# Issuing the second group of first loads from ScalarE's queue instead of SyncE's

### What is the reference?

```python
# layernorm(x) is the query, ctx_1024 is key and value; B, S, D = 4, 512, 256; H, DH = 16, 16
q = (layernorm(x) @ W_q).reshape(b, s, H, 2 * DH).transpose(0, 2, 1, 3)
k = (ctx @ W_k).reshape(b, s, H, 2 * DH).transpose(0, 2, 1, 3)
v = (ctx @ W_v).reshape(b, s, H, DH).transpose(0, 2, 1, 3)
s1 = einsum('bhqd,bhkd->bhqk', q1, k1) * SCALE + attn_mask
s2 = einsum('bhqd,bhkd->bhqk', q2, k2) * SCALE + attn_mask
attn = softmax(s1) - lam * softmax(s2)
out = rmsnorm(einsum('bhqk,bhkd->bhqd', attn, v)) * rms_scale * (1.0 - LAMBDA_INIT)
x = x + out.transpose(0, 2, 1, 3).reshape(b, s, H * DH) @ W_o
```

### What does the change do?

The three loads of `rest_in` are taken out of SyncE's stream, where they stood between the first mask and the first packs, and are put into ScalarE's stream, after its wait for W_k and W_q and ahead of its copy that reorders W_k. Sizes, targets and semaphore are the same.

```diff
-                load_x(slice(0, TOK_TILES), S["x_in"])
+                sp.dma_start(x_res[:, 0:TOK_TILES, :], A["x"].rearrange("b (q p) d -> p (b q) d", p=P)[:, 0:TOK_TILES, :]).then_inc(S["x_in"], 16)
                 load_ctx(0)
                 load_weights(((raw_w[:, 0], "W_k"), (raw_w[:, 1], "W_q")), S["w_in"])
 
                 sp.wait_ge(S["w_in"], 32)
                 load_mask(0, 0)
-                load_x(slice(TOK_TILES, ALL_TILES), S["rest_in"])
-                load_weights(((wv, "W_v"), (wo, "W_o")), S["rest_in"])
                 pack(0, 0)
                 pack(0, 1)
                 load_mask(0, 1)
...
+                def load_rest():
+                    act.dma_start(x_res[:, TOK_TILES:ALL_TILES, :], A["x"].rearrange("b (q p) d -> p (b q) d", p=P)[:, TOK_TILES:ALL_TILES, :]
+                                  ).then_inc(S["rest_in"], 16)
+                    for w, name in ((wv, "W_v"), (wo, "W_o")):
+                        act.dma_start(w[:, :, :], A["L0_xattn_" + name].rearrange("(k p) n -> p k n", p=P)).then_inc(S["rest_in"], 16)
+
                 act.wait_ge(S["dve_setup"], 1)
                 root(slice(0, TOK_TILES))
                 for n, (kind, i) in enumerate(START):
                     if (kind, i) == ("qk", 0):
                         act.wait_ge(S["w_in"], 32)
+                        load_rest()
                         act.copy(*by_maps(0)).then_inc(S["wk_ready"], 1)
                     copy_product(kind, i, 0, START_BANKS[n])
```

More of the change, by code:

```diff
@@ L227, in pack @@
                                      ).then_inc(S[f"packed{i % 2}"], 16)
-                def load_x(tiles, signal):
-                    sp.dma_start(x_res[:, tiles, :], A["x"].rearrange("b (q p) d -> p (b q) d", p=P)[:, tiles, :]).then_inc(signal, 16)
                 def load_weights(names, signal):
```

### What does the profiler show before the change?

How to read it: one execution, slowest core, us unless ns; L and a number is a source line. 1 busy time by engine, 2 the same in 40 slices (tenths; PEclk the granted TensorE clock), 3 DMA queues, 4 the chain that set the end, 5 groups by cost and what they waited for, 6 DMA issues and landing times. The chain is left out here.

```text
span 1501.9 us, 19767 instructions
## 1 busy us (share of the span) xinstructions
PE 1277.7 (85%) x6081; PEld 697.0 (46%) x6082; DVE 1092.7 (73%) x2494; ACT 868.5 (58%) x1876; POOL 345.9 (23%) x234
## 2 busy tenths in 40 slices
PE   4888888888888877599999958989899999999953
PEld 2344444444544444466999822346224623453332
DVE  5999989998999999541222247653887588757898
ACT  3999989999999999323111106532554156416621
POOL 2212100220022000012000056810771077008500
PEclk8999979997999899769999969999999999999976
DMA  7678843683478342276655450110011001100100
GB/s 224 190 222 228 209 132 128 175 225 107 146 190 210 113 137 89 93 262 207 205 165 184 137 188 2 29 29 14 1 29 29 28 0 28 28 14 1 29 1 28
DMA packets 105728, 167.37 MB, mean 111 GB/s; under 512 B 8872, under 2 KB 63224, under 8 KB 104368
## 3 DMA queue, kind: packets, MB, share of 16 engines
q1 hardware_dynamic: 100352, 158.67, 35.5%
q0 software_dynamic: 1984, 4.72, 1.0%
q10 hardware_dynamic: 3312, 3.02, 0.6%
HBM read 130.74 MB, written 10.47 MB: 94 GB/s over the span
## 5 line engine op out<-in xcount | busy, mean ns | idle before, releaser
L456 ACT ACTIVATE a_prob<-a_prob,a_neg_max 128x512 f32<-128x512 f32 x512 | 368.3, 728 | 19.9 <-DVE a_neg_max L578 19.0
L578 DVE CUSTOM_DVE_ANT_0 a_prob<-a_bank,a_mask 128x512 f32<-128x512 f32 x512 | 332.1, 675 | 2.1 <-PE a_bank L350 2.1
L350 PE MATMUL a_bank<-a_k_packed,a_q_packed 96*128 96x512 bf16 x512 | 189.8, 406 | 85.2 <-DVE a_neg_max L578 68.4
L596 DVE SCALAR_TENSOR_TENSOR a_attn<-a_prob,a_coef 128x512 f32<-128x512 f32 x256 | 198.3, 775 | 16.4 <-PE a_bank L350 12.5
L1736 ACT ACTIVATE c_prob<-c_prob 128x1024 f32<-128x1024 f32 x128 | 135.0, 1056 | 122.2 <-DVE c_prob L1862 121.5
L1862 DVE TENSOR_SCALAR c_prob<-c_scores 128x1024 f32<-128x1024 f32 x128 | 153.5, 1211 | 55.1 <-PE c_scores L1435 53.6
L359 PE MATMUL a_bank<-ident,a_attn 128*128 128x128 f32 x1024 | 167.3, 288 | 7.1 <-ACT a_attnT L464 5.8
L359 PEld LDWEIGHTS a_bank<-ident,a_attn 128*128 128x128 f32 x1024 | 126.6, 147 | 99.4 <-issue 58.0
L1382 POOL TENSOR_TENSOR c_key_sum<-c_key_sum,c_prob 128x1024 f32<-128x1024 f32 x64 | 151.9, 2374 | 8.8 <-POOL c_key_sum L1382 4.0
L1435 PE MATMUL c_scores<-c_qT,kT 64*128 64x512 f32 x512 | 136.7, 644 | 18.1 <-DVE c_prob L1862 13.9
L464 ACT COPY a_attnT<-a_bank 128x512 f32<-128x512 f32 x256 | 148.7, 582 | 5.5 <-PE a_bank L359 5.1
(11 more groups left out here) (287 smaller groups left out, 1783.7 us busy)
## 6 DMA issues: line engine op xcount, KB each, us to landing
a_mask<-in_mask_Bx16xSxS_ff_dram SPq DMA_DIRECT2D x64, 1024.0 KB, 5.4
b_w<-in_L_ffn_W_dram SPq DMA_DIRECT2D x24, 1024.0 KB, 4.9
a_k_packed<-a_part SPq DMA_DIRECT2D x96, 128.0 KB, 5.4
a_q_packed<-a_part SPq DMA_DIRECT2D x96, 128.0 KB, 5.7
b_w_all<-in_L_ffn_W_dram SPq DMA_DIRECT2D x8, 1024.0 KB, 12.5
c_recip_b<-c_recip_d SPq DMA_DIRECT2D x14, 512.0 KB, 5.6
x_sorted<-zeros SPq DMA_DIRECT2D x24, 128.0 KB, 5.5
b_x_slots<-x_sorted SPq DMA_DIRECT2D x24, 128.0 KB, 2.9
```

The source lines that it names most:

```text
L350: pe.matmul(score_ps[n % 4][:, :], q_packed[:, hm, q * P:(q + 1) * P], k_packed[:, hm, :], start=True, stop=True).then_inc(S["scores"], 1)
L456: act.activation(tile, tile, ACT.Exp, bias=neg_max[:, h % 2, q, m:m + 1], scale=-1.0, accum_out=row_sum[:, h % 2, m, q:q + 1]).then_inc(S[ ...
L578: dve.tensor_tensor_reduce(prob[:, h % 2, q, m, :], score_ps[(u * MAPS + m) % 4][:, :], mask[:, h % 2, q, :], -1.0, 3.0e38, ALU.add, ALU.m ...
L596: dve.scalar_tensor_tensor(out=attn[:, h % 2, q, :], in0=prob[:, h % 2, q, 1, :], scalar=coef[:, h % 2, q:q + 1], in1=prob[:, h % 2, q, 0, ...
```

### What were the times without the change?

| | before |
|---|---|
| median of 3 runs | 1502.83 us |
| lowest, highest | 1498.61, 1502.96 us |
| profiled execution, its own time | 1503.66 us |
| its span | 1501.9 us |
| mean granted TensorE clock | 0.923 |
| PE, DVE, ACT, POOL busy | 1277.7, 1092.7, 868.5, 345.9 us |
| x of batches 1 to 3: KB, issue to landing | 1536.0 KB, 9.6 us |
| W_v, W_o: KB, issue to landing | 256.0 KB each, 9.8 and 8.5 us |

### What was predicted before the run?

The prediction took batch 0's serial chain from ScalarE's W_k copy to the first scores as the bound: 1502.8 + 3 = about 1505.5 us, forecast as 1505 us, 8 times in 10 between 1500.5 and 1508.5 us.

### Faster or slower?

The edit hardly moved the run time (+0.31%).

| | before | after |
|---|---|---|
| median of 19 runs | 1502.83 us | 1506.94 us |
| lowest, highest | 1498.61, 1505.25 us | 1502.64, 1511.79 us |
| profiled execution, its own time | 1503.66 us | 1503.10 us |
| its span, mean granted TensorE clock | 1501.9 us, 0.923 | 1501.4 us, 0.932 |
| first score matmul in the profiled execution | 31.51 us | 35.48 us |

The ratio of all runs is 1.0031, 95% interval 1.0021 to 1.0041, so the change costs 0.0031 x 1502.83 = 4.7 us (3.2 to 6.2). This ratio, by which totals are compared throughout, is not the quotient of the two medians, which lie 4.1 us apart. The profiled execution of after is among the shortest of its 19 runs, so its span says nothing on the difference. What a single trace does show well is the order and the distances in the first 36 us.

The account below looks back on a forecast made before the run.

Parts of the forecast that it names:

- taking the loads off SyncE's queue buys nothing: Batch 0 preparation: SyncE's three issues end at 17.47 us, first pack goes at 21.47 us, so emptying its queue gains nothing.
- what ScalarE loses there is lost to the whole kernel: Start of batch 0: products, parts, packs and scores all come about 3 us later, and nothing behind takes it back.
- the issues cost 3 us: ScalarE ahead of the W_k copy: three issues, 1.5 us at least, about 4 us with queue waits; 3 us taken between.
- Less than 0.3%: Whole kernel: change within 0.3%, chance 0.74; slower by over 0.3% 0.19, faster by over 0.3% 0.07.
- The slower end that the prediction named: New queue shares DMA engines with first mask; 2.4 us waits double, ScalarE loses 6.4 us, giving 1509 us; no own chance.
- the loads' readers have room: Statistics that waited for the loads until 24.80 us: loads land about when they did, and scores are later too.

### Why was the prediction right in its mechanism and short in size?

**The main cause.** The change costs 4.7 us (ratio 1.0031, 1.0021 to 1.0041) because ScalarE spends 4.37 us on issuing three loads ahead of its copy of W_k, and that copy is the first link of a chain in which everything waits: k and q products, parts, twelve packs, scores. In the traces the copy starts 4.49 us later and the first score matmul 3.97 us later (35.48 against 31.51 us); the 0.7 us between that and 4.7 us lie within the interval of the total, 3.2 to 6.2 us. Two further kernels settle it from both sides. With the loads left in ScalarE's queue but issued right behind the copy, the ratio is 1.000 (0.9988 to 1.0012). With the loads put back in SyncE's queue and only the copy delayed by 3.93 us, it is 1.0026 (1.0015 to 1.0037). The granted TensorE clock is no rival: its median is 0.928 over the 19 runs with the change and 0.928 over the 27 runs of the kernel before that were taken beside the experiments.

**That taking the loads off SyncE's queue buys nothing: right.** SyncE had been done with them at 17.47 us and idle until the first part was ready at 21.47 us; its packs took 3.94 us for six before and 3.93 us after. The room made in its queue was in a stretch that ended with a wait for something else. The kernel with the loads issued behind the copy tests it: SyncE is rid of them there too, ScalarE pays nothing, and the whole is no faster than before (1.000, 0.9988 to 1.0012).

The Trainium skill, page "DMA: Bandwidth & Descriptors", section "Issuing engines are not separate DMA queues", says that transfers started by different engines run on the same 16 DMA engines, and that issuing from several saves only the sequencer's time to start them, usually small beside the transfer. These traces agree with the first half as far as they go: the last of the three loads landed at 24.75 us from the other queue, and the wait for it had ended at 24.80 us before. The second half does not hold here: the three issues took 4.37 us, beside 7.9 to 10.4 us from issue to landing, and they were charged to an engine that had work waiting behind them.

**That what ScalarE loses there is lost to the whole kernel: right, but for about half a microsecond.** A delay of 19.44 us, made with ten extra copies, lengthened the whole kernel by 19.5 us (15.6 to 23.5, four runs). The start is a stretch for which all the rest waits, and nothing in the 1500 us behind it gives time back that could be told from this interval. The prediction held that nothing takes it back; within the start a small part did come back: the shift was 4.49 us at the copy, 4.21 us at the first pack and 3.97 us at the scores.

**That the issues cost 3 us: too little, and this is the step that failed.** The prediction took a middle between 1.5 us (three issues without a wait) and about 4 us (as they had been on SyncE), allowing that a fresh queue might hold them up less. It held them up slightly more: 4.37 us in all, against 4.03 us from first start to last end on SyncE. The issue of W_v behind x took 3.20 us on ScalarE against 2.29 us on SyncE, that of W_o 0.63 against 1.15 us. The forecast of 3 us lies just below the measured interval, 3.2 to 6.2 us. The sum was also rounded down twice: 1502.8 + 3 is 1505.8 us, written as 1505.5 and then forecast as 1505. The range, 1500.5 to 1508.5 us, held the median of 1506.94 us, but it was wide enough to hold no change as well, so that speaks little for the 3 us. Less than 0.3%, to which the prediction gave a chance of 0.74, was missed by the measured ratio of 1.0031, though its interval reaches on both sides of that line.

**What the 4.37 us are.** With W_v and W_o issued first and x last, the three issues took 0.47, 0.48 and 0.49 us, 1.51 us in all; so the long one is a wait of the issue that comes behind the 1536 KB of x in the same queue. What it waits for is not shown. It is not the end of x's transfer: that landed at 13.11 + 10.2 = 23.3 us, and the issue of W_v was over at 16.83 us. Nor is a large load ahead enough by itself, since x took 0.51 us behind the 1024 KB mask on SyncE. Why it was longer on ScalarE (3.07 and 3.20 us in two kernels, with SyncE's mask in the other queue) than on SyncE (2.25 to 2.46 us in three) was not tried. The slower end that the prediction named, in which the mask doubles the waits inside the last two issues from 2.4 us and ScalarE loses 6.4 us, did not happen: those waits, counted against the 0.47 us of the first issue, were 2.9 us.

**That the loads' readers have room: right.** Before, VectorE's statistics over x of the other batches waited 1.06 us for the loads, until 24.80 us; after, they start at 27.56 us behind VectorE's own work.

### What carries over to other kernels?

A DMA is issued on some engine's time, and before loads are moved to an engine to free a queue, its next instruction has to be looked at: here it headed the critical chain and the issues were paid nearly in full (4.37 us of issuing, 3.97 us at the first scores), while SyncE, waiting for its next part, had paid nothing. On an engine that also computes, try the issues right behind a compute instruction and not ahead of it, where its next work is far enough off: here that alone took the cost from 4.7 us to none that could be measured, with the issues over at 17.02 us and the next work at 18.66 us. Try the order of the loads too: here the issue behind the largest was the one that waited, and with the largest last the same three loads took 1.51 instead of 4.37 us to issue.

### What was not expected of the hardware?

ScalarE issues DMAs while its own activation runs. With the loads written behind the W_k copy, the copy ran from 12.77 to 14.73 us, and the first of the three issues began at 12.78 us; all three were over at 17.02 us, and the next activation, at 18.66 us, waited for a product of TensorE and not for them. The order in the program was kept, but the stream did not wait for a compute instruction to end before it went on to an issue, whereas with the issues ahead of the copy the copy did wait for them (17.52 us, behind issues that ended at 17.48 us).

The Trainium skill, page "Perfetto Trace Analysis", section "Per-instruction lifecycle: what the profiler-reported window actually captures", says that the sequencer pushes an instruction into a wait queue and is then free to fetch the next one. The 0.01 us between the start of the copy and that of the first issue agree with it.
